# Two buffers for the rotation tables, loaded two tiles ahead, and the norm's root taken before the tables are formed

### What does this kernel compute?

```python
def _rmsnorm(x, w):
    rms = jnp.linalg.norm(x, axis=-1, keepdims=True) / math.sqrt(x.shape[-1])
    return w * (x / (rms + EPS))
def _apply_rope(x, cos, sin):
    d = x.shape[-1] // 2
    x1, x2 = (x[..., :d], x[..., d:])
    c = cos[None, :, None, :]
    s = sin[None, :, None, :]
    return jnp.concatenate([x1 * c + x2 * s, -x1 * s + x2 * c], axis=-1)
...
q = (x @ Wq.T).reshape(b, t, H, D)      # H = 16, D = 128
k = (x @ Wk.T).reshape(b, t, G, D)      # G = 4
v = (x @ Wv.T).reshape(b, t, G, D)
q = _apply_rope(_rmsnorm(q, q_norm_w), cos, sin)
k = _apply_rope(_rmsnorm(k, k_norm_w), cos, sin)
att = SOFT_CAP * jnp.tanh(att / SOFT_CAP)
att = jax.nn.softmax(att, axis=-1)
...
x = x + _L0_attn_ref(_layernorm(x), ...)
x = x + _L0_ffn_ref(_layernorm(x), ...)
```

### Which lines change?

The table rows in DRAM become 192 columns wide in place of 256 (the cosines, which stood twice, stand once). Two buffers of 192 columns take the place of one of 256, with a semaphore each; tiles 0 and 1 are loaded at the start and tile i+2 during tile i, where it was tile i+1. Forming a table takes two Pool operations in place of one, the first reading the cosines twice. In Pool's program the root for tile i+2 stands ahead of the tables of tile i+1; in a tile with query units its place moves nothing.

```diff
@@ -296,7 +296,7 @@
     agu = din("agu", [128, CC * 152])
     ad = din("ad", [128, NF * 72])
     bd = din("bd", [72, C])
-    tabs = din("tabs", [T, 256])
+    tabs = din("tabs", [T, 192])
     mask_in = din("mask_in", [128, 256], BF16)
     step_in = din("step_in", [128, 64], BF16)
     pick_in = din("pick_in", [48, NJ], BF16)
@@ -376,7 +376,7 @@
         ta = sb(s1, "ta", [128, 2 * 512], F32)
         tb = sb(s1, "tb", [128, 512], F32)
         sqb = sb(s1, "sqb", [128, 512], F32)
-        raw = sb(s1, "raw", [128, 256], F32)
+        raw = sb(s1, "raw", [128, 2 * 192], F32)
         kt = sb(s1, "kt", [128, 256], F32)
         qt = sb(s1, "qt", [128, 256], F32)
         wr = sb(s1, "wr", [128, 512], F32)
@@ -419,7 +419,7 @@
 
 
         const_ld = S("const_ld"); idb_ld = S("idb_ld"); wr_ld = S("wr_ld"); x_ld = [S(f"x_ld{i}") for i in range(8)]; x2_ld = [S(f"x2_ld{i}") for i in range(6)]
-        tab_ld = S("tab_ld"); tab_rd = S("tab_rd")
+        tab_ld = [S("tab_ld0"), S("tab_ld1")]; tab_rd = S("tab_rd")
         kv_ld = [S(f"wk_ld{i}") for i in range(4)]; vw_ld = [S(f"wv_ld{i}") for i in range(4)]; wq_ld = [S(f"wq_ld{i}") for i in range(4)]
         wo_ld = [S(f"wo_ld{i}") for i in range(4)]
         own_v = S("own_v"); own_p = S("own_p")
@@ -547,10 +547,11 @@
             return (n - 4 * NT) // 6 + 1
 
         def tab_load(e, i):
-            if i > 0:
-                e.wait_ge(tab_rd, i)
+            if i > 1:
+                e.wait_ge(tab_rd, i - 1)
             slot = TILES[i][1]
-            e.dma_start(raw[:], tabs[slot * 128:(slot + 1) * 128, :]).then_inc(tab_ld, 16)
+            e.dma_start(raw[:, (i % 2) * 192:(i % 2) * 192 + 192], tabs[slot * 128:(slot + 1) * 128, :]
+                        ).then_inc(tab_ld[i % 2], 16)
 
         def sync_prog(e):
             e.dma_start(idb[:], idb_in).then_inc(idb_ld, 16)
@@ -560,6 +561,7 @@
             for k in range(2):
                 e.dma_start(wr[:, k * 256:(k + 1) * 256], wrow[k][None, :].broadcast_to([128, 256])
                             ).then_inc(wr_ld, 16)
+            tab_load(e, 1)
             for n in range(4, 11):
                 x_load(e, n)
             e.dma_start(mk[:], mask_in).then_inc(const_ld, 16)
@@ -605,8 +607,8 @@
                     x_load(e, 4 * NT + 4 * it[1] + 9)
                 elif kind == "m" and it[2] == 3:
                     _, i, _ = UNITS[it[1]]
-                    if it[1] == FIRST_UNIT[i] and i + 1 < NT:
-                        tab_load(e, i + 1)
+                    if it[1] == FIRST_UNIT[i] and i + 2 < NT:
+                        tab_load(e, i + 2)
                 elif kind == "t":
                     uk, i, g = UNITS[it[1]]
                     if uk == "q":
@@ -719,16 +721,24 @@
             return ta[:, (NKQ[u] % 2) * 512:(NKQ[u] % 2) * 512 + 512]
 
         def tables(e, i):
-            e.wait_ge(tab_ld, 16 * (i + 1))
+            e.wait_ge(tab_ld[i % 2], 16 * (i // 2 + 1))
             if i == 0:
                 e.wait_ge(wr_ld, 32)
             else:
                 e.wait_ge(mbd, NKQ[FIRST_UNIT[i]])
             own = TILES[i][0] == "q"
-            ins = e.tensor_tensor(kt[:], raw[:], wr[:, 0:256], op=ALU.mult)
+            r0 = (i % 2) * 192
+
+            def turn_rows(dst, w0):
+                po(e.tensor_tensor(dst[:, 0:128].rearrange("p (a z) -> p a z", a=2),
+                                   raw[:, r0:r0 + 64].unsqueeze(1).broadcast_to([128, 2, 64]),
+                                   wr[:, w0:w0 + 128].rearrange("p (a z) -> p a z", a=2), op=ALU.mult))
+                return e.tensor_tensor(dst[:, 128:256], raw[:, r0 + 64:r0 + 192], wr[:, w0 + 128:w0 + 256],
+                                       op=ALU.mult)
+            ins = turn_rows(kt, 0)
             if own:
                 po(ins)
-                ins = e.tensor_tensor(qt[:], raw[:], wr[:, 256:512], op=ALU.mult)
+                ins = turn_rows(qt, 256)
             ins.then_inc(tab_rd, 1)
 
         def rstd(e, i):
@@ -792,10 +802,10 @@
                     u = it[1]
                     uk, i, g = UNITS[u]
                     nxt = FIRST_UNIT[i + 1] if i + 1 < NT else NU1
+                    if u == FIRST_UNIT[i] + 1 and i + 2 < NT:
+                        rstd(e, i + 2)
                     if u == nxt - 1 and i + 1 < NT:
                         tables(e, i + 1)
-                    if u == FIRST_UNIT[i] + 1 and i + 2 < NT:
-                        rstd(e, i + 2)
                     if i < 8:
                         wq_piece(e, 2 * i + (uk == "v"))
                 elif kind == "vs":
@@ -1578,7 +1588,7 @@
     inv_freq = 1.0 / 10000.0 ** (np.arange(0, 128, 2, dtype=np.float64) / 128)
     fr = np.outer(np.arange(T, dtype=np.float64), inv_freq)
     co, si = np.cos(fr), np.sin(fr)
-    tabs = np.concatenate([co, co, si, -si], axis=1).astype(f32).reshape(NT, 128, 256)
+    tabs = np.concatenate([co, si, -si], axis=1).astype(f32).reshape(NT, 128, 192)
 
     step = np.zeros((128, 64), bf16)
     step[:, 0:16] = 1.0
@@ -1594,7 +1604,7 @@
     for core in range(2 * B):
         b, s = core // 2, core % 2
         xt = x[b].reshape(NJ, 2, 128, C)
-        tt = tabs.reshape(NJ, 2, 128, 256)
+        tt = tabs.reshape(NJ, 2, 128, 192)
         if s == 1:
             xt = xt[:, ::-1]
             tt = tt[:, ::-1]
@@ -1604,7 +1614,7 @@
         m0 = np.where(kp <= qq, big, small)
         m1 = np.full((128, 128), big if s == 1 else small)
         maps.append(dict(
-            xw=cont(xt.reshape(T, C)), tabs=cont(tt.reshape(T, 256)),
+            xw=cont(xt.reshape(T, C)), tabs=cont(tt.reshape(T, 192)),
             wk=wk, wv=wv, wq=wq, wo=wo, wrow=wrow, bo=ins["L0_attn_bo"],
             ebias=ins["L0_ffn_expert_bias"], wgu=wgu, wd=wd, agu=agu, ad=adc, bd=bdc,
             mask_in=np.concatenate([m0, m1], axis=1).astype(bf16),
```

### Where does the old version spend its time?

One profiled execution on the slowest core, in us unless ns is written; L12 is line 12 of the kernel. 1 busy time (PEld: TensorE's weight loads), 2 busy tenths in 40 slices (PEclk: granted clock), 3 DMA queues, 4 the chain that ended last, 5 costly groups with the idle time before them and its releaser, 6 DMA issues.

```text
span 3596.4 us, 55938 instructions; the slowest of 8 cores (3578.1 to 3596.4 us)
## 1 busy us (share of the span) xinstructions
PE 3275.0 (91%) x19622; PEld 1629.8 (45%) x19622; DVE 1175.9 (33%) x2644; ACT 1250.3 (35%) x1429; POOL 603.7 (17%) x792
## 2 busy tenths in 40 slices
PE   3788889999799897758999999999989999999999
PEld 1344455555455554333444444454434444444444
DVE  3676566666366553204211111110011111111000
ACT  1137778787588788991000000000000000000000
POOL 2454444444211111001000000000000000000000
PEclk9899999999899999999999999999999999999999
DMA  7622112213755453116644443556474444434551
GB/s 157 141 79 68 57 57 69 63 51 80 142 127 119 112 138 90 32 32 129 123 80 77 75 75 73 93 112 132 127 127 75 76 78 79 79 72 96 120 118 60
DMA packets 136848, 331.77 MB, mean 92 GB/s; under 512 B 16760, under 2 KB 54584, under 8 KB 120448
## 3 DMA queue, kind: packets, MB, share of 16 engines
q0 software_dynamic: 34656, 180.38, 28.9%
q1 hardware_dynamic: 101920, 147.82, 14.0%
HBM read 436.90 MB, written 54.82 MB: 137 GB/s over the span
## 4 chain that ended last, share of the span: by engine, by line
PE 75%; DVE 7%; issue 6%; DMA 5%; ACT 4%; POOL 1%; DVEq 1%; SPq 0%; ACTq 0%; POOLq 0%
PE ps_u L1458 11%; PE ps_t L1434 8%; PE ps_v L1436 8%; PE ps_s L1434 8%; PE ps_s L1436 8%; PE ps_u L1298 7%; PE ps_v L1458 6%; PE ps_v L1341 5%; PE ps_s L1323 5%; PE ps_u L1389 5%; ACT eb L873 3%; DMA raw<-tabs 2%; DMA xe<-xw 1%; DVE eb L1025 1%; DVE ta L987 1%
## 5 line engine op out<-in xcount | busy, mean ns | idle before, releaser
L864 ACT ACTIVATE th<-ps_s 128x1024 f32<-128x1024 f32 x544 | 557.4, 1025 | 287.6 <-PE ps_s L1323 263.2
L873 ACT ACTIVATE eb<-th 128x1024 bf16<-128x1024 f32 x544 | 572.0, 1052 | 1.0 <-PE ps_v L1341 1.0
L1298 PE MATMUL ps_u<-wreg,lnT 128*128 128x512 bf16 x2048 | 547.7, 391 | 2.0 <-DVE tb L992 1.8
L1434 PE MATMUL ps_s<-wreg 128*128 128x512 bf16 x1376 | 522.7, 380 | 10.5 <-DVE hT L1230 10.5
L1434 PE MATMUL ps_t<-wreg 128*128 128x512 bf16 x1376 | 523.0, 380 | 0.0
L1436 PE MATMUL ps_v<-wreg 128*128 128x512 bf16 x1376 | 522.7, 380 | 0.0
L1436 PE MATMUL ps_s<-wreg 128*128 128x512 bf16 x1376 | 522.5, 380 | 0.0
L1341 PE MATMUL ps_v<-vv,eb 128*128 128x129 bf16 x4352 | 348.7, 225 | 109.1 <-DVE eb L1025 80.1
L1341 PEld LDWEIGHTS ps_v<-vv,eb 128*128 128x128 bf16 x4352 | 287.2, 100 | 259.5 <-issue 204.1
L1458 PE MATMUL ps_u<-wreg,hT 128*128 128x512 bf16 x1806 | 398.3, 380 | 3.1 <-DVE hT L1230 2.9
L1323 PE MATMUL ps_s<-qa,kf 128*128 128x512 bf16 x1088 | 333.2, 388 | 48.5 <-ACT th L864 43.1
(11 more groups left out here) (129 smaller groups left out, 2892.0 us busy)
## 6 DMA issues: line engine op xcount, KB each, us to landing
wreg<-wgu POOLq DMA_DIRECT2D x86, 1088.0 KB, 8.7
xq<-xw SPq DMA_DIRECT2D x160, 256.0 KB, 4.9
wreg<-wd POOLq DMA_DIRECT2D x40, 1024.0 KB, 19.0
xq<-bo POOLq DMA_DIRECT2D x64, 256.0 KB, 6.6
x1d<-xq SPq DMA_DIRECT2D x64, 256.0 KB, 3.4
io<-x1d SPq DMA_DIRECT2D x64, 256.0 KB, 3.3
out<-io SPq DMA_DIRECT2D x64, 256.0 KB, 3.5
xe<-xw SPq DMA_DIRECT2D x32, 256.0 KB, 3.9
```

The source lines that it names most:

```text
L864: a.activation(th_of(n), ps_s[:, :], ACT.Tanh, scale=1.0 / KSCALE).then_inc(td, 1)
L873: a.activation(eb[:, (m % NE) * 1024:(m % NE) * 1024 + 1024], th_of(m), ACT.Exp, scale=50.0).then_inc(ed, 1)
L1298: ins = t.matmul(pb[5 + u % 2][:, 0:512], lnT[:, sl + a * 128:sl + (a + 1) * 128], wreg[:, base + cc * 512:base + (cc + 1) * 512], start=( ...
L1434: t.matmul(pb[2 * sp][:, 0:512], page(pg, cc * 128, (cc + 1) * 128), mv3, start=(cc == 0), stop=False)
```

### How fast was the old version?

| | us |
|---|---|
| median of 3 runs | 3600.1 (3598.22 to 3668.85) |
| profiled execution | 3597.97 |
| its span, slowest core (core 3) | 3596.4 |
| spans of the eight cores | 3578.1 to 3596.4 |
| TensorE (PE) busy | 3275.0 (91%) |
| VectorE (DVE) busy | 1175.9 (33%) |
| ScalarE (ACT) busy | 1250.3 (35%) |
| Pool busy | 603.7 (17%) |

### Did it help?

The edit hardly moved the run time (-0.43%).

The changed kernel takes 3586.14 us as a median against 3600.7 us before, 14.6 us less; the ratio is 0.9957, with a 95% interval of 0.9944 to 0.9969. The forecast was 3568 us, 32 us less. The repeat, in another series of runs, took 3576.93 and 3579.36 us against 3602.24 us, 23 to 25 us less, so the gain of the slowest core differs by some 10 us between series. The median of an execution's eight cores is steadier: in that series it fell from 3586.7 to 3569.3 us, 17 us.

A forecast was written before the change was run, and what follows sets the result against it. The prediction took the table-load ring, then DMA transfers, to bound the early projection tiles. From 3600 us it took 22 us for early tiles and 10 us for the late wait, added 0.5 us: 3568 us, range 3547 to 3588 us.

The forecast's parts named there:

- a ring ahead of the root: Projection pass, first eight tiles: table load (8.80 us), forming (0.72 us), root (0.53 us), then VectorE's normalising; period 13.1 us.
- transfers set the next pace: First eight tiles after the change: DMA work of 9.3 us per tile, period 9.9 us, 22 us saved over seven periods.
- the longest wait of TensorE, 23.4 us: Projection pass: the longest of TensorE's 11 waits for normalising, ascribed to a table load landing after 24.05 us.
- the late table load: Projection pass, where output weights keep the DMA engines busy: a table load of 24.05 us, taken as causing TensorE's longest wait.
- The row of waits: Projection pass: TensorE's 11 waits for normalising, 74.8 us in all, longest 23.4 us, the other ten 51.4 us.
- the late wait: TensorE's 23.4 us wait during output-weight loading; about 10 us counted as gain, since x and weights still have to land.
- the way to the other side: Pool's wait for statistics before forming tables costs half to one us in each of 31 tiles; near 3615 us, no separate chance.

### Why was the prediction too large?

The main cause of the measured gain of 14.6 us (3600.7 to 3586.14) is that a table's load no longer stands between two tiles: Pool waited 61.2 us for such loads on one core and waits 1.0 us now. The measured time lies inside the stated range, but the gain came out less than half as large as forecast, because much of the time in which the engines had waited for tables is now waiting for other transfers. In another series the same change brought 23 to 25 us on the slowest core (17 us by the median of the cores), still less than the 32 us.

**That the load and the forming of a table lay in a ring ahead of the root: right.** Either way out of it brings at least this gain. With two buffers and Pool's old order the kernel took 3577.62 and 3575.53 us, with one buffer and the root ahead 3583.02 us, with both 3586.14 us and in another series 3577 to 3579 us. The two halves of the change do the same thing and do not add.

**That transfers set the next pace, at 9.9 us per tile, for 22 us over seven periods: mis-sized.** From the first rotation to the first query table the cores' median fell from 97.8 to 89.7 us, 8.1 us. The mean period of the seven fell from 13.3 to 11.8 us. The term was built on a mean DMA share (0.71 of 13.1 us). A mean share does not tell when a given transfer lands: half of the periods are 10.3 us or shorter, but on each core one to three loads of a quarter of x, of 13.6 to 22.7 us, hold the chain, where no x load took more than 12.2 us before the change. With half the bytes of the query weights those landings vanish, the mean period is 9.6 us and the stretch 74.3 us. The Trainium skill's "DMA: Bandwidth & Descriptors", section "Issuing engines are not separate DMA queues", says that transfers from different issuers run on the same 16 DMA engines and interleave there. The trace agrees: x comes by SyncE's queue and the weights by Pool's, and halving the weights' bytes cut x's median landing on one core from 10.4 to 6.3 us.

**That the longest wait of TensorE, 23.4 us, was the late table load: wrong.** The row of waits held the whole pass, and its longest wait was set beside the longest load, with nothing but the likeness of the two numbers to join them. The 23.4 us belong to the first 60 us, where TensorE waits for the first tiles of x, and 21.7 us of it are still there. The early tiles held 20.2 us of the 74.8 and the late load 9.3 us.

**That 10 us of the late wait would be gained: the late periods gained that, but the sum had no term for what the pass's end gives back.** The last three table periods, which hold the late load, fell from 52.7 to 39.9 us, 12.8 us. Then, from the last table to the first corrected attention row, the time went from 23.4 to 33.1 us, 9.7 us back, and another 3.3 us behind that, so next to nothing of the late gain is left. What is left of the pass's gain behind the early tiles, 5.1 us, is about what the middle of the pass saved, 5.3 us. The output weights had been paced by Pool's wait for the late table. Now their sixteen loads are issued sooner and closer together (over 48.2 us in place of 59.8, medians of the cores), and on the chain of one core the store of the attention rows and their reload, needed next, land after 28.62 and 25.80 us, where it was 3.06 and 17.03 us. With half the bytes of the output weights these landings are 4.0 and 4.7 us as medians and the stretch from the last table to the first corrected row is 26.7 us; with the root ahead but the single buffer kept, where the late table still holds Pool back, it is 25.5 us. The forecast did expect the transfers to take some of it, but from the last tiles of x, not from the attention rows.

**That waiting for the statistics ahead of the table might cost, as the way to the other side: it did cost, though far less than the 3615 us of that rival.** With two buffers the root ahead took 87.6 to 89.7 us in the first eight tiles and the old order 78.8 to 79.1 us. At the end the cores' medians are 3 to 5 us apart. The cost lies in late loads of x, which make up 36 to 38 us of the early chain with the root ahead and 17 to 22 us without; why they land later in this order stays open.

**A theory of our own that fell.** It looked as if the weights' transfers took back a part of this change's gain in particular, and the change would be worth 25 to 35 us without them. With both weights' bytes halved it is worth 11.2 us (3567.37 to 3556.18): the table's load lands in about 6 us in place of 9 then, so there is less to gain. The transfers set both the price of the old ring and that of what follows it.

### What carries over to other kernels?

When a load is taken out of a ring of waits in a stretch where the DMA engines are busy for much of the time (here 71%), count the gain as the old ring less the landings of the transfers that come next, at the landing times of the busiest tiles rather than at the mean share. A wait that holds back an issuer of bulk loads also paces them, so ask which small, urgent transfer will stand behind them once the wait is gone. Cut a row of waits into stretches before its longest wait is given a cause.

### What did the runs show of the hardware that was not expected?

- The same loads landed much later once the table's load was out of the ring. With two 512 KB weight loads per tile on Pool's queue, no 256 KB quarter of x took more than 12.2 us to land in the early tiles of the kernel before, at a mean period of 13.3 us; at 11.8 us in the changed kernel 62 of 244 took 15 us or more, up to 22.7 us. The mean period alone does not decide it: with one buffer and the root ahead it was 11.7 us and the longest of these landings 14.8 us. With 256 KB weight loads and a period of 9.6 us the longest took 9.4 us.
- A DMA share at its top does not tell how long a landing takes. Between 888 and 913 us the share was 1.02 in both kernels, but the longest landing of a 128 KB store of attention rows between 860 and 940 us was 19.2 us before and 28.1 us after, as medians of the cores. With the output weights' bytes halved, the median of the same stores was 4.0 us on one core.
- The first eight tiles differed by 2 to 5 us in the median of the cores between three executions whose instructions up to there are the same (89.7, 87.6 and 84.7 us), while with half of the query weights' bytes the stretch took 74.3 or 74.4 us on every core.
